# A local softmax whose exponentials run in parts of 64 columns on ScalarE, with the row maximum as bias and the sums collected by the same instructions

## The chip, the cores and the metric

The kernel runs on the 8 cores of one Trainium2 chip. Each core computes one piece of the sequence of one of two batch elements, with no exchange between cores: it recomputes the tokens in front of its piece that the local attention layers look back to. The metric is the device time of the slowest core in microseconds (us). Three runs of the kernel before gave a median of 437.24 us (436.73 to 442.06).

## The reference

The model is a small gated block: a wide cross-attention, a mixture of experts, a narrow cross-attention, and then six layers of local attention with a feed-forward part. Only the local attention's softmax is touched. Cut to that:

```
bq = q.reshape(b, h, nw, w, d)                 # w = 32 queries of a window
sim = einsum('bhwie,bhwje->bhwij', bq, bk2) * 8.0   # 64 keys: the window before and its own
sim = where(mask, -finfo.max, sim)
attn = softmax(sim, -1)                        # over 64 keys
out = einsum('bhwij,bhwje->bhwie', attn, bv2)
```

There are 16 heads of 64 numbers, and a softmax row is 64 keys long. Everything is float32.

## The kernel before, in words

The first 90 us compute the cross-attentions and the experts. Then `local_stage` works through 14 units, each one tile of 128 tokens in one layer. Thirteen of them are whole; one computes keys and values alone. Nine of the whole units attend in both blocks of 64 tokens and have **two groups** of scores; four attend in one block and have **one group**. That makes 22 groups. A group is one PSUM bank of 128 rows by 512 columns: 8 windows (`u`) of 64 keys side by side, each with its own row maximum and its own row sum. `SC[g]` is the bank of group `g`, `by_window` the view of it as 8 times 64.

The softmax of a group goes through three engines:

- TensorE writes the scores into `SC[g]` (`scores`, L1215);
- VectorE (DVE) takes 8 maxima (`row_max`, L1555), subtracts them from the bank into `probs` (`subtract_max`, L1561);
- ScalarE (ACT) takes the exponential of all 512 columns in place (`exp`, L1400);
- VectorE sums the 8 windows and inverts the sums (`invert`, L1565 and L1568);
- GpSimd (POOL) multiplies by the inverses (`normalise_probs`, L1703), and TensorE transposes the result (`transpose_probs`, L1224) for the product with the values (`attend`, L1248).

Each engine has its own order, written out by hand in a function `step(this, next)`: it finishes the attention and the feed-forward part of unit `this` while it projects, squares, rotates and normalises queries and keys of unit `next`. Nothing else reorders work, and engines meet through counting semaphores. Three places matter here:

- On ScalarE a step ends with `shift_x`, a table load (L1477, the table of the exponential) and `exp(next, 0)` if the unit has two groups. The following step begins with `exp` of the last group, and then come `square(next, 0..2)` (L1396) of the next unit's projections, and the copies of the transposed probabilities (L1413).
- On VectorE a step begins with `row_max`, `subtract_max` of the last group, `invert` of every group, and only then `rotate_cos` (L1498), `rotate_sin` (L1504) and `sum_squares` (L1512) of the next unit, which feed the root of the norms (up to L1540). `rotate_cos` also waits for the square of its piece (`squared`). In the same step, later, stand `row_max(next, 0)` and `subtract_max(next, 0)` of the next unit's first group, ahead of `hidden` (L1592) of the feed-forward part.
- On GpSimd a step begins with `normalise_probs` of every group, then `join` (L1689) and `normalise` (L1697) of the next unit's heads.

Of the kernel before, what the change touches and what calls it, by code (L numbers as in the profile page):

```python
# [19 lines left out]
ALU = mybir.AluOpType  # L20
ACT = mybir.ActivationFunctionType
AX = mybir.AxisListType.X
# [67 lines left out]
class Memory:  # L90
# [13 lines left out]
    def sem(self, name):  # L104
        return self.ctx.enter_context(self.nc.semaphore(name))
# [6 lines left out]
def need(eng, s, value):  # L112

    if value > 0:
        eng.wait_ge(s, value)
# [886 lines left out]
def local_buffers(mem):  # L1002

    lb = Weights()
    shelf = Shelf(mem, 0)
    lb.v_raw = shelf.put("v_raw", [P, 2, INNER])
    lb.v_win = shelf.put("v_win", [P, 2, INNER])
    lb.probs = shelf.put("probs", [P, 2, 8 * SEEN])
    lb.pT = shelf.put("pT", [P, 2, 512])
    lb.gel = shelf.put("gel", [P, FC, P])  # L1010
    assert shelf.offset == FRONT_AT
    lb.xs = shelf.put("xs", [P, P + 1])
    lb.kT = shelf.put("kT", [P, PAIRS, WIN + P])
    lb.qT = shelf.put("qT", [P, PAIRS, 4, HALF])
    lb.aT = shelf.put("aT", [P, PAIRS, P])
    lb.floor = shelf.put("floor", [P, HEADS])
    lb.factor = shelf.put("factor", [P, 2, 3, HEADS])
    lb.cos_l = shelf.put("cos_l", [P, 2, 2, HD])
    lb.sin_l = shelf.put("sin_l", [P, 2, 2, HD])
    lb.row_top = shelf.put("row_top", [P, 2, 8])  # L1020
    lb.rowsum = shelf.put("rowsum", [P, 2, 8])
    lb.rowinv = shelf.put("rowinv", [P, 2, 8])
    lb.mid = shelf.put("mid", [P, 2, D])
    lb.midb = shelf.put("midb", [P, D])
    lb.st = shelf.put("st", [P, 6])
    lb.mv = shelf.put("mv", [P, 2, 2])
    lb.lnr = shelf.put("lnr", [P, 2, 2])
    lb.xn = shelf.put("xn", [P, D])
    lb.xnT = shelf.put("xnT", [P, P])
    lb.hT = shelf.put("hT", [P, FC, P])  # L1030
    lb.squares = shelf.put("squares", [P, 4, 512])
    lb.kept = shelf.put("kept", [P, 4, 512])
    lb.turned = shelf.put("turned", [P, 4, 512])
    lb.heads = shelf.put("heads", [P, 4, 512])
    lb.magic = mem.sbuf("magic", [P, HEADS], I32)
    lb.band16 = mem.sbuf("band16", [P, TILES, 2, SEEN], BF16)
    lb.setup_done, lb.band_ready = mem.sem("setup_done"), mem.sem("band_ready")
    return lb

def local_stage(mem, w, lw, lb, f, x_all, x_in, ident, ident16, bank, gate, out, block):
# [14 lines left out]

    xs, squares, kept, turned, heads = lb.xs, lb.squares, lb.kept, lb.turned, lb.heads
    cos_l, sin_l, factor, qT, kT = lb.cos_l, lb.sin_l, lb.factor, lb.qT, lb.kT
    v_raw, v_win, probs, row_top, rowsum, rowinv = lb.v_raw, lb.v_win, lb.probs, lb.row_top, lb.rowsum, lb.rowinv
    pT, aT, mid, midb, st, mv, lnr = lb.pT, lb.aT, lb.mid, lb.midb, lb.st, lb.mv, lb.lnr  # L1060
    floor, magic, xn, xnT, gel, hT = lb.floor, lb.magic, lb.xn, lb.xnT, lb.gel, lb.hT
    minus_half, shift = f.minus_half[:, 0:1], lw.shift
# [16 lines left out]
    root_step = sem("root_step")  # L1079
    normed, normed_last, keys_kept, mid_done, xn_done, hidden_done, x_done = (  # L1080
        sem(n) for n in ("normed", "normed_last", "keys_kept", "mid_done", "xn_done", "hidden_done", "x_done"))
    summed, inverted = sem("summed"), sem("inverted")
    rotated, max_step, shifted = (sem(n) for n in ("rotated", "max_step", "shifted"))
    ln_step, ln_root, midb_done, tables_done, bias_ready = (
        sem("local_" + n) for n in ("ln_step", "ln_root", "midb_done", "tables_done", "bias_ready"))
    joined, probs_done = sem("joined"), sem("probs_done")
# [69 lines left out]
    def _(pe):  # L1156
# [70 lines left out]
        def attend(i, g):  # L1227

            pe.wait_ge(prob_copied, GROUPS[i] + g + 1)
            if g == 0:  # L1230
                pe.wait_ge(shifted, GROUPS[i + 1])
                need(pe, attn_copied, 2 * WHOLES[i])
                pe.wait_ge(v_placed, 16 * PLACES[i + 1])
            both = both_blocks(i)
# [126 lines left out]
    def _(act):  # L1361
# [34 lines left out]
            act.activation(squares[:, p, :], PIECE[p][:], ACT.Square).then_inc(squared, 1)  # L1396

        def exp(i, g):
            act.wait_ge(shifted, GROUPS[i] + g + 1)
            act.activation(probs[:, g, :], probs[:, g, :], ACT.Exp).then_inc(exp_done, 1)  # L1400

        def copy_values(n, c):
            act.wait_ge(v_out, 2 * n + c + 1)
# [84 lines left out]
    def _(dve):  # L1488
# [61 lines left out]
        def by_window(ap):  # L1550
            return ap.rearrange("p (u k) -> p u k", k=SEEN)

        def row_max(i, g):
            dve.wait_ge(score_out, GROUPS[i] + g + 1)
            dve.tensor_reduce(row_top[:, g, :], by_window(SC[g][:]), AX, ALU.max).then_inc(max_step, 1)  # L1555

        def subtract_max(i, g):
            dve.wait_ge(max_step, GROUPS[i] + g + 1)
            need(dve, prob_T, GROUPS[i])
            top = row_top[:, g, :].unsqueeze(2).broadcast_to([P, 8, SEEN])  # L1560
            dve.tensor_tensor(by_window(probs[:, g, :]), by_window(SC[g][:]), top, ALU.subtract).then_inc(shifted, 1)  # L1561

        def invert(i, g):
            dve.wait_ge(exp_done, GROUPS[i] + g + 1)
            dve.tensor_reduce(rowsum[:, g, :], by_window(probs[:, g, :]), AX, ALU.add).then_inc(summed, 1)  # L1565
            need(dve, probs_done, GROUPS[i])
            dve.wait_ge(summed, GROUPS[i] + g + 1)
            dve.reciprocal(rowinv[:, g, :], rowsum[:, g, :]).then_inc(inverted, 1)  # L1568

        def ln_stats(i):  # L1570
# [40 lines left out]
        def step(this, next):  # L1611
            if whole(this):
                g = GROUPS_OF(UNITS[this]) - 1
                row_max(this, g)
                subtract_max(this, g)
                invert(this, 0)
            if both_blocks(this):
                invert(this, 1)
# [37 lines left out]
                normalise_last(next)  # L1656
            if both_blocks(next):
                row_max(next, 0)
                subtract_max(next, 0)
            if whole(this):  # L1660
                hidden(this, 0)
                hidden(this, 1)
# [213 lines left out]
```

## Time and profile before

| what | value |
|---|---|
| median of three runs | 437.24 us |
| the profiled execution, its time | 436.5 us |
| its span on the slowest core | 434.7 us |
| TensorE matmul busy | 343.7 us, 79% |
| VectorE busy | 301.7 us, 69%, 790 instructions |
| ScalarE busy | 229.4 us, 53%, 443 instructions |
| GpSimd busy | 200.3 us, 46% |

Spans of the eight cores run from 428.1 to 434.7 us. The profiled execution is 0.7 us under the median and 1.8 us longer than its own span. Busy shares are averages over the whole program; what an edit is worth is read from the timeline of the stretch in which it stands, where the question is which work ends last before each engine goes on.

### The profile page before, as it was taken

To read this page: it belongs to the slowest core of one execution; us is meant where nothing else is said; L and a number is where in the kernel's file an instruction comes from. 1 tells how busy PE (TensorE), PEld (TensorE's weight loads), DVE (VectorE), ACT (ScalarE), POOL (GpSimd) and SP (SyncE) were. 2 spreads that over 40 slices of the span, in tenths; PEclk is the share of its full clock that TensorE was granted. 3 is DMA by queue.
4 is the path that set the end of the run, shared out by engine and by line. 5 is a ranking of instruction groups with operands and counts; after the bars stand their busy time and mean duration, and the time that the engine had idled before them with its cause. 6 is when DMAs were issued, how large, how long until landed. Compare 5 with 4: busy or idle time off the path is not lost.

```text
span 434.7 us, 9357 instructions; the slowest of 8 cores (428.1 to 434.7 us)
## 1 busy us (share of the span) xinstructions
PE 343.7 (79%) x3529; PEld 241.6 (56%) x3529; DVE 301.7 (69%) x790; ACT 229.4 (53%) x443; POOL 200.3 (46%) x226
## 2 busy tenths in 40 slices
PE   3977996983889988767888888878787878787674
PEld 3864763942556766424656556564556455554473
DVE  1456697568496966396979797958887797868502
ACT  1345413432456565535675766656476747664522
POOL 3463043536263736263737374653747374636200
PEclk9999887785588888868999999989999999998965
DMA  8859970001101050101010601052102410110100
GB/s 202 203 127 256 277 246 14 2 1 37 38 0 50 2 195 2 34 0 50 2 50 2 209 22 50 2 153 100 48 3 72 180 49 2 52 24 7 44 2 9
DMA packets 19479, 30.60 MB, mean 70 GB/s; under 512 B 6624, under 2 KB 13931, under 8 KB 18667
## 3 DMA queue, kind: packets, MB, share of 16 engines
q1 hardware_dynamic: 19347, 29.97, 24.3%
q8 instruction: 28, 0.46, 0.4%
q14 instruction: 16, 0.13, 0.1%
q10 hardware_dynamic: 88, 0.04, 0.0%
HBM read 22.04 MB, written 0.10 MB: 51 GB/s over the span
## 4 chain that ended last, share of the span: by engine, by line
PE 27%; POOL 25%; issue 25%; DVE 18%; ACT 2%; DMA 1%; POOLq 0%; SPq 0%; DVEq 0%; ACTq 0%
POOL heads L1689 12%; POOL heads L1697 5%; POOL probs L1703 5%; PE bank L1215 4%; PE bank L1285 2%; PE bank L433 2%; PE bank L1196 2%; PE bank L1300 2%; DVE xn_all L683 2%; PE bank L1292 2%; POOL lnr L1720 2%; DVE row_top L1555 1%; DVE probs L1561 1%; PE bank L381 1%; DMA s_wk<-in_L_xattn_W_K 1%
## 5 line engine op out<-in xcount | busy, mean ns | idle before, releaser
L1689 POOL TENSOR_TENSOR heads<-kept,turned 128x512 f32<-128x512 f32 x54 | 68.0, 1269 | 14.5 <-DVE turned L1504 14.5
L1697 POOL TENSOR_TENSOR heads<-heads,factor 128x512 f32<-128x512 f32 x41 | 48.7, 1202 | 53.1 <-DVE factor L1540 53.1
L1703 POOL TENSOR_TENSOR probs<-probs,rowinv 128x512 f32<-128x512 f32 x22 | 22.5, 1042 | 85.1 <-DVE rowinv L1568 85.1
L1175 PE MATMUL bank<-wqkv,xs 128*128 128x512 f32 x108 | 57.5, 659 | 1.8 <-ACT xs L1391 1.7
L1196 PE MATMUL bank<-ident,heads 128*128 128x128 f32 x216 | 36.3, 309 | 18.2 <-POOL heads L1697 18.1
L1196 PEld LDWEIGHTS bank<-ident,heads 128*128 128x128 f32 x216 | 27.8, 160 | 25.0 <-POOL heads L1697 24.9
L1498 DVE TENSOR_TENSOR kept<-bank,cos_l 128x512 f32<-128x512 f32 x54 | 37.0, 685 | 3.3 <-ACT squares L1396 3.3
L1555 DVE TENSOR_REDUCE row_top<-bank 128x8 f32<-128x512 f32 x22 | 15.2, 692 | 31.8 <-PE bank L1215 31.3
L1380 ACT COPY qT<-bank 64x512 f32<-64x512 f32 x52 | 30.1, 580 | 12.9 <-PE bank L1196 12.6
L1504 DVE TENSOR_TENSOR turned<-bank,sin_l 128x512 f32<-128x512 f32 x54 | 36.8, 681 | 0.0
L1512 DVE TENSOR_REDUCE factor<-squares 128x8 f32<-128x512 f32 x54 | 36.3, 675 | 0.0
L1396 ACT ACTIVATE squares<-bank 128x512 f32<-128x512 f32 x54 | 30.1, 597 | 10.2 <-PE bank L1175 9.7
L1181 PE MATMUL bank<-wqkv,xs 128*128 128x512 f32 x56 | 34.4, 700 | 0.9 <-DVE turned L1504 0.9
L1375 ACT COPY kT<-bank 128x512 f32<-128x512 f32 x28 | 16.4, 586 | 35.2 <-PE bank L1196 35.2
L1257 PEld LDWEIGHTS bank<-wo,aT 128*128 128x128 f32 x208 | 27.0, 209 | 11.2 <-ACT aT L1423 11.1
L1175 PEld LDWEIGHTS bank<-wqkv,xs 128*128 128x128 f32 x108 | 19.9, 206 | 20.1 <-issue 15.0
L1257 PE MATMUL bank<-wo,aT 128*128 128x128 f32 x208 | 29.1, 298 | 2.0 <-ACT aT L1423 1.2
L1224 PE MATMUL bank<-ident,probs 128*128 128x128 f32 x88 | 15.6, 304 | 16.8 <-POOL probs L1703 16.7
L1215 PEld LDWEIGHTS bank<-kT,qT 128*64 128x64 f32 x704 | 24.1, 147 | 7.1 <-issue 7.1
L1215 PE MATMUL bank<-kT,qT 128*64 128x64 f32 x704 | 27.3, 235 | 0.0
L1224 PEld LDWEIGHTS bank<-ident,probs 128*128 128x128 f32 x88 | 10.0, 147 | 29.5 <-POOL probs L1703 29.3
L1248 PEld LDWEIGHTS bank<-pT,v_win 64*64 64x64 f32 x768 | 20.9, 145 | 9.2 <-ACT pT L1413 8.7
(207 smaller groups left out, 762.0 us busy)
## 6 DMA issues: line engine op xcount, KB each, us to landing
wqkv<-in_L_ffn_Wqkv SPq DMA_DIRECT2D x6, 1536.0 KB, 9.3
v_win<-v_raw SPq DMA_DIRECT2D x21, 256.0 KB, 3.2
v_win<-v_raw SPq DMA_DIRECT2D x18, 128.0 KB, 3.1
w<-in_L_ffn_W SPq DMA_DIRECT2D x6, 341.0 KB, 8.5
w_ew<-in_L_ffn_ew SPq DMA_DIRECT2D x2, 512.0 KB, 5.5
w<-in_L_ffn_W SPq DMA_DIRECT2D x2, 384.0 KB
s_wk<-in_L_xattn_W_K SPq DMA_DIRECT2D x1, 512.0 KB, 5.8
s_wq<-in_L_xattn_W_Q SPq DMA_DIRECT2D x1, 512.0 KB, 7.5
```

The costliest lines, as they stand in the source:

```text
L1175: pe.matmul(PIECE[p][:], xs[:, 0:P], wqkv[:, layer % 2, first:first + 512], start=True, stop=True).then_inc(qk_out, 1)
L1181: pe.matmul(VALUES[c][:], xs[:, 0:P], wqkv[:, UNITS[n][0] % 2, first:first + 512], start=True, stop=True).then_inc(v_out, 1)
L1196: ins = pe.transpose(TR[p % 2][:, P * k:P * k + P], heads[:, p, P * k:P * k + P], ident[:])
L1215: ins = pe.matmul(sc[HALF * half:HALF * half + HALF, SEEN * u:SEEN * u + SEEN], qT[:, pair, 2 * block + half, :], kT[:, pair, first:first ...
L1257: ins = pe.matmul(MX[1][:, 0:D], aT[:, k, :], wo[:, UNITS[i][0], k, :], start=(k == 0), stop=(k == PAIRS - 1))
L1380: ins = act.copy(qT[rows, pairs, :, WIN * h:WIN * h + WIN], src)
L1498: dve.tensor_tensor(by_head(kept[:, p, :]), by_head(PIECE[p][:]), table, ALU.mult)
L1504: dve.tensor_tensor(halves(turned[:, p, :]), halves(PIECE[p][:])[:, :, ::-1, :], table, ALU.mult)\
L1512: dve.tensor_reduce(factor[:, p // 2, 0, cols], by_head(squares[:, p, :]), AX, ALU.add).then_inc(root_step, 1)
L1689: pool.tensor_tensor(heads[:, p, :], kept[:, p, :], turned[:, p, :], ALU.add).then_inc(joined, 1)
L1697: pool.tensor_tensor(h, h, r, ALU.mult).then_inc(normed, 1)
L1703: pool.tensor_tensor(p, p, r, ALU.mult).then_inc(probs_done, 1)
```

## The change

The exponential of a group becomes eight ScalarE instructions of 64 columns. Each reads its window straight from the scores' PSUM bank, adds the negated row maximum as a per-row bias, writes `probs`, and gives the sum of its 64 results as a second output. VectorE keeps the maximum (now negated in the same instruction) and the reciprocal; the subtraction and the sum of every group are gone from it. The waits follow: `exp` waits for the maximum (`max_step`), for the transposes of the unit before (`prob_T`) and for its reciprocals (`inverted`); `row_max` waits for the unit before's exponentials; `attend` waits for `exp_done` where it waited for `shifted`.

```diff
-            act.wait_ge(shifted, GROUPS[i] + g + 1)
-            act.activation(probs[:, g, :], probs[:, g, :], ACT.Exp).then_inc(exp_done, 1)
+            act.wait_ge(max_step, GROUPS[i] + g + 1)
+            need(act, prob_T, GROUPS[i])
+            need(act, inverted, GROUPS[i])
+            for u in range(8):
+                cols = slice(SEEN * u, SEEN * u + SEEN)
+                ins = act.activation(probs[:, g, cols], SC[g][:, cols], ACT.Exp, bias=minus_top[:, g, u:u + 1],
+                                     accum_out=rowsum[:, g, u:u + 1])
+            ins.then_inc(exp_done, 1)
...
         def row_max(i, g):
             dve.wait_ge(score_out, GROUPS[i] + g + 1)
-            dve.tensor_reduce(row_top[:, g, :], by_window(SC[g][:]), AX, ALU.max).then_inc(max_step, 1)
-
-        def subtract_max(i, g):
-            dve.wait_ge(max_step, GROUPS[i] + g + 1)
-            need(dve, prob_T, GROUPS[i])
-            top = row_top[:, g, :].unsqueeze(2).broadcast_to([P, 8, SEEN])
-            dve.tensor_tensor(by_window(probs[:, g, :]), by_window(SC[g][:]), top, ALU.subtract).then_inc(shifted, 1)
+            need(dve, exp_done, GROUPS[i])
+            dve.tensor_reduce(minus_top[:, g, :], by_window(SC[g][:]), AX, ALU.max, negate=True).then_inc(max_step, 1)
 
         def invert(i, g):
             dve.wait_ge(exp_done, GROUPS[i] + g + 1)
-            dve.tensor_reduce(rowsum[:, g, :], by_window(probs[:, g, :]), AX, ALU.add).then_inc(summed, 1)
             need(dve, probs_done, GROUPS[i])
-            dve.wait_ge(summed, GROUPS[i] + g + 1)
             dve.reciprocal(rowinv[:, g, :], rowsum[:, g, :]).then_inc(inverted, 1)
...
             if g == 0:
-                pe.wait_ge(shifted, GROUPS[i + 1])
+                pe.wait_ge(exp_done, GROUPS[i + 1])
```

ScalarE's order at the border of two steps, for a unit with two groups, before (`probs` are the exponentials, `squares` the next unit's, `xs` its shifted input):

```order
L1388 COPY xs<-xs 64x1
L1389 COPY xs<-bank 64x128
L1391 COPY xs<-bank 64x128
L1477 ACT_TABLE_LOAD
L1400 ACTIVATE probs<-probs 128x512 x2
L1396 ACTIVATE squares<-bank 128x512 x2
L1413 COPY pT<-bank 128x512 x2
```

and with the change:

```order
L1388 COPY xs<-xs 64x1
L1389 COPY xs<-bank 64x128
L1391 COPY xs<-bank 64x128
L1483 ACT_TABLE_LOAD
L1404 ACTIVATE probs,rowsum<-bank,minus_top 128x64 x16
L1396 ACTIVATE squares<-bank 128x512 x2
L1419 COPY pT<-bank 128x512 x2
```

Two instructions have become sixteen at the same place, between the table load and the squares.

VectorE's order around the same border, from the first group's maximum to the first rotation of the next unit, before:

```order
L1555 TENSOR_REDUCE row_top<-bank 128x8
L1561 TENSOR_TENSOR probs<-bank,row_top 128x512
L1592 SCALAR_TENSOR_TENSOR hT<-bank,bias,gel 128x128 x2
L1592 SCALAR_TENSOR_TENSOR hT<-bank,bias,gel 85x128
L1600 SCALAR_TENSOR_TENSOR xn_all<-bank,valid,midb 128x128
L1555 TENSOR_REDUCE row_top<-bank 128x8
L1561 TENSOR_TENSOR probs<-bank,row_top 128x512
L1565 TENSOR_REDUCE rowsum<-probs 128x8
L1568 RECIPROCAL rowinv<-rowsum 128x8
L1565 TENSOR_REDUCE rowsum<-probs 128x8
L1568 RECIPROCAL rowinv<-rowsum 128x8
L1498 TENSOR_TENSOR kept<-bank,cos_l 128x512
```

and with the change:

```order
L1562 TENSOR_REDUCE minus_top<-bank 128x8
L1591 SCALAR_TENSOR_TENSOR hT<-bank,bias,gel 128x128 x2
L1591 SCALAR_TENSOR_TENSOR hT<-bank,bias,gel 85x128
L1599 SCALAR_TENSOR_TENSOR xn_all<-bank,valid,midb 128x128
L1562 TENSOR_REDUCE minus_top<-bank 128x8
L1567 RECIPROCAL rowinv<-rowsum 128x8 x2
L1504 TENSOR_TENSOR kept<-bank,cos_l 128x512
```

Four instructions of 512 columns are gone, and nothing else has changed its place.

## Rows read from the trace of the kernel before

**Rows 1.** The page, part 1: busy us (share of the span) and instructions of each engine.

```profile
PE 343.7 (79%) x3529; PEld 241.6 (56%) x3529; DVE 301.7 (69%) x790; ACT 229.4 (53%) x443; POOL 200.3 (46%) x226
```

**Rows 2.** The page, part 4: the chain that ended last, shares of the span by line.

```profile
POOL heads L1689 12%; POOL heads L1697 5%; POOL probs L1703 5%; PE bank L1215 4%; PE bank L1285 2%; PE bank L433 2%; PE bank L1196 2%; PE bank L1300 2%; DVE xn_all L683 2%; PE bank L1292 2%; POOL lnr L1720 2%; DVE row_top L1555 1%; DVE probs L1561 1%; PE bank L381 1%; DMA s_wk<-in_L_xattn_W_K 1%
```

**Rows 3.** Waits from 200 to 400 us: us in total, times, longest.

```profile
POOL probs L1703 <- DVE rowinv L1568: 56.2, 9, 7.7
POOL heads L1697 <- DVE factor L1540: 33.8, 17, 3.2
```

**Rows 4.** Timeline, two-group border: start us, us, engine line op [idle before <-releaser].

```profile
247.00 1.28 ACT L1477 ACT_TABLE_LOAD   x1
247.62 0.69 DVE L1555 TENSOR_REDUCE row_top<-bank 128x8 f32<-128x512 f32 x1 [1.80 <-PE bank L1215]
248.30 1.40 ACT L1400 ACTIVATE probs<-probs 128x512 f32<-128x512 f32 x2
248.34 0.69 DVE L1561 TENSOR_TENSOR probs<-bank,row_top 128x512 f32<-128x512 f32 x1
...
249.72 1.57 ACT L1396 ACTIVATE squares<-bank 128x512 f32<-128x512 f32 x3
...
249.87 0.63 DVE L1565 TENSOR_REDUCE rowsum<-probs 128x8 f32<-128x512 f32 x1
250.03 1.04 POOL L1703 TENSOR_TENSOR probs<-probs,rowinv 128x512 f32<-128x512 f32 x1 [5.98 <-DVE rowinv L1568]
250.61 0.20 DVE L1568 RECIPROCAL rowinv<-rowsum 128x8 f32<-128x8 f32 x1
250.74 0.69 DVE L1498 TENSOR_TENSOR kept<-bank,cos_l 128x512 f32<-128x512 f32 x1
```

**Rows 5.** Timeline around the first group's subtraction, same step.

```profile
243.06 0.83 PE L1292 MATMUL bank<-xnT,w 128*128 128x128 f32 x6
243.13 0.69 DVE L1561 TENSOR_TENSOR probs<-bank,row_top 128x512 f32<-128x512 f32 x1
...
243.93 0.86 DVE L1592 SCALAR_TENSOR_TENSOR hT<-bank,bias,gel 128x128 f32<-128x128 f32 x3
```

**Rows 6.** Timeline, one-group border.

```profile
293.47 1.28 ACT L1477 ACT_TABLE_LOAD   x1
...
294.01 0.69 DVE L1555 TENSOR_REDUCE row_top<-bank 128x8 f32<-128x512 f32 x1 [1.73 <-PE bank L1215]
...
297.05 0.69 DVE L1498 TENSOR_TENSOR kept<-bank,cos_l 128x512 f32<-128x512 f32 x1
```

**Rows 7.** Timeline, the border whose first exponential ran early, and the last one.

```profile
201.16 0.63 ACT L1400 ACTIVATE probs<-probs 128x512 f32<-128x512 f32 x1
...
205.25 0.69 DVE L1498 TENSOR_TENSOR kept<-bank,cos_l 128x512 f32<-128x512 f32 x1
...
407.07 0.63 ACT L1400 ACTIVATE probs<-probs 128x512 f32<-128x512 f32 x1
...
409.76 2.04 POOL L1703 TENSOR_TENSOR probs<-probs,rowinv 128x512 f32<-128x512 f32 x2 [7.12 <-DVE rowinv L1568]
```

**Rows 8.** Timeline of ScalarE: short instructions back to back, without and with a bias.

```profile
21.34 0.23 ACT L606 COPY s_kT<-bank 128x77 f32<-128x77 f32 x1
21.46 0.27 ACT L606 COPY s_wqT<-bank 128x128 f32<-128x128 f32 x1
...
243.26 0.87 ACT L1438 ACTIVATE gel<-bank,bias 128x128 f32<-128x128 f32 x3 [1.70 <-PE bank L1285]
```

**Rows 9.** ScalarE's groups by form, whole span: xcount, busy us, mean ns of one.

```profile
L1413 ACT COPY pT<-bank 128x512 f32<-128x512 f32 x22 | 12.9, 586 | 14.7 <-PE bank L1224 14.7
...
L1388 ACT COPY xs<-xs 64x1 f32<-64x1 f32 x14 | 2.6, 188 | 7.2 <-PE bank L1162 7.1
...
L581 ACT COPY s_pT<-bank 128x128 f32<-128x128 f32 x3 | 0.8, 268 | 0.3 <-PE bank L424 0.2
```

**Rows 10.** Windows: stretch, us, busy of five engines, then the granted clock.

```profile
137.50:161.20 23.70, 22.18 (x273) 15.54 (x274) 18.46 (x49) 15.32 (x29) 12.74 (x14) 0.81 0.21 65
...
225.00:247.60 22.60, 19.13 (x273) 13.28 (x272) 18.93 (x48) 15.01 (x29) 12.71 (x14) 1.00 0.20 64
```

More of the change, by code:

```diff
@@ L1019, in local_buffers @@
     lb.sin_l = shelf.put("sin_l", [P, 2, 2, HD])
-    lb.row_top = shelf.put("row_top", [P, 2, 8])
+    lb.minus_top = shelf.put("minus_top", [P, 2, 8])
     lb.rowsum = shelf.put("rowsum", [P, 2, 8])
@@ L1058, in local_stage @@
     cos_l, sin_l, factor, qT, kT = lb.cos_l, lb.sin_l, lb.factor, lb.qT, lb.kT
-    v_raw, v_win, probs, row_top, rowsum, rowinv = lb.v_raw, lb.v_win, lb.probs, lb.row_top, lb.rowsum, lb.rowinv
+    v_raw, v_win, probs, minus_top, rowsum, rowinv = lb.v_raw, lb.v_win, lb.probs, lb.minus_top, lb.rowsum, lb.rowinv
     pT, aT, mid, midb, st, mv, lnr = lb.pT, lb.aT, lb.mid, lb.midb, lb.st, lb.mv, lb.lnr
@@ L1081, in local_stage @@
         sem(n) for n in ("normed", "normed_last", "keys_kept", "mid_done", "xn_done", "hidden_done", "x_done"))
-    summed, inverted = sem("summed"), sem("inverted")
-    rotated, max_step, shifted = (sem(n) for n in ("rotated", "max_step", "shifted"))
+    inverted = sem("inverted")
+    rotated, max_step = sem("rotated"), sem("max_step")
     ln_step, ln_root, midb_done, tables_done, bias_ready = (
@@ L1614, in step @@
                 row_max(this, g)
-                subtract_max(this, g)
                 invert(this, 0)
@@ L1658, in step @@
                 row_max(next, 0)
-                subtract_max(next, 0)
             if whole(this):
```

## The prediction

> **What bounds the kernel now.** I read the busy shares first, and they do not decide it: VectorE is at 69%, ScalarE at 53%, and no engine is full [rows 1]. The chain of waits comes next: it runs through many short pieces on GpSimd, TensorE and VectorE, with the heads' additions, the probabilities, the scores and the row maximum in it [rows 2]. So the local stage is a ring of dependent steps, and what counts is the latency from one to the next. The waits name the two places where GpSimd starves: it waits 56.2 us for the reciprocals of the row sums and 33.8 us for the factors of the norms, between 200 and 400 us alone [rows 3]. Both are fed by VectorE's in-order queue.
>
> The timeline of one border shows the ring at the place of the change [rows 4]. ScalarE's table load ends at 248.28 and the two exponentials run from 248.30 to 249.70; the squares start at 249.72. VectorE takes the second group's maximum from 247.62, subtracts, sums twice, inverts twice, and starts the next unit's first rotation at 250.74. From there it works nearly without a gap to the factors for which GpSimd waits. **The start of that rotation is my measuring point**: whatever moves it moves the rest of the step.
>
> **What is removed.** Per group VectorE loses a subtraction of 0.69 us and a sum of 0.63 to 0.69 us, about 29.7 us of its busy time over 22 groups [rows 4]. That is not the gain. The subtraction of a first group stands ahead of the feed-forward product, but that product starts at 243.93, just behind TensorE's matmuls, which end at 243.89; without the subtraction it waits for those [rows 5]. I give this nothing, and with TensorE as cover gone it would be worth at most 0.1 us, as the subtraction ends at 243.82. The removed pieces at the border count only through the measuring point.
>
> **What is added: the price c of one window.** ScalarE had one exponential per group and now issues eight, 176 in all. The trace has no exponential of 64 columns and no instruction that gives a sum, so I bound c, the time from one such instruction to the next. Three activations with a bias and 128 columns take 0.87 us together, one alone about 0.36, so the next starts 0.256 us after the last [rows 8]. Copies of 512 and of 128 columns take 0.586 and 0.268 us, so 64 columns fewer are 0.053 us less [rows 9]. That makes c = 0.20 us if the sum costs nothing. If the sum is read out by an instruction of its own that overlaps nothing, c is the whole activation (0.36 − 0.05 = 0.31) and the smallest ScalarE instruction of the trace, 0.188 us for one column [rows 9], together 0.50 us. The other end comes from the first copy of 77 columns, behind which the next started after 0.12 us [rows 8]: c = 0.12 if neither bias nor sum cost anything when instructions follow each other. I take c = 0.30: the bias is in the 0.20 that a row shows for just this kind of instruction, and a short readout that overlaps its neighbours should add about 0.10, between the 0.12 − 0.064 = 0.056 that the short copy costs beyond its 77 columns and the 0.188 of a whole one.
>
> By the Trainium skill (ScalarE: Activation LUTs, "What ACT_TABLE_LOAD costs") an activation with a bias column takes about 280 ns plus 0.833 ns per element, and neighbours overlap by about 93 ns. For 128 columns that makes 0.294 us from start to start, where the trace has 0.256; for 64 columns it makes 0.24, and with the 0.10 for the sum the total below would be +35 us and not +28.
>
> **Each kind of border, with the measuring point.** The last exponential of a border still has about 0.11 us to run when another could start (0.36 − 0.256), the first square then takes 0.60, and VectorE starts 0.03 later: 0.74 us after the slots of the exponentials.
>
> - Two groups behind a table load, seven times. Exponentials start at 248.30 as before, since the first group's maximum is long there and the second is ready at 248.31. The rotation starts at 248.30 + 16c + 0.74 where it was 250.74: **16c − 1.70**.
> - The border at 202 us, where the first exponential ran early because no table was loaded: 201.16 + 16c + 0.74 against 205.25 [rows 7]: **16c − 3.35**.
> - One group, four times. The maximum ends at 294.70, the table load at 294.75 [rows 6], so the exponentials start at 294.76 instead of waiting for the subtraction: 294.76 + 8c + 0.74 against 297.05: **8c − 1.55**.
> - The last border has no next unit; its point is the start of GpSimd's second multiplication, before at 410.76 (the two end at 411.80 and one takes 1.04) [rows 4, 7]. Now 407.07 + 16c + 0.14 for the end and the semaphore + 0.28 for the reciprocal: **16c − 3.27**.
>
> The sum is (7 × 16 + 16 + 4 × 8 + 16)c − (7 × 1.70 + 3.35 + 4 × 1.55 + 3.27) = **176c − 24.7 us**. With c = 0.30 it is 52.8 − 24.7 = +28.1 us. The break-even is c = 0.14.
>
> The other path of the step is later by less: GpSimd's second multiplication starts at 248.30 + 16c + 0.42 where it was at 251.07, which is 16c − 2.35, and the transposes, copies and matmuls behind it follow. Squares and copies queue behind the sixteen exponentials on ScalarE, and that is counted, since the rotation waits for the square. The added waits cost nothing: the transposes and reciprocals of the unit before are a step old, and TensorE's new wait for the exponentials stands behind its wait for the copied probabilities. No DMA moves.
>
> **The number.** The profiled execution took 436.5 us with a span of 434.7, 0.7 under the median of the runs. 436.5 + 28.1 = 464.6, and about 465 against a median of 437.24.
>
> **Rivals.**
>
> - *The sum is free*, c = 0.20: 10.5 us more, 448. For it: the front's short ScalarE instructions overlap each other. Against: the instruction has a second output with its own address, and a write of its own must go somewhere. 10%.
> - *The sum is read by an instruction that overlaps nothing*, c = 0.50: 63.3 us more, 500. For it: the exponentials and the squares behind them do not overlap at all in the trace (249.70 to 249.72, [rows 4]), so kinds that alternate may not. Against: the short copies of the front overlap. 10%.
> - *The other side: short exponentials follow each other as fast as short copies*, c = 0.12: 176 × 0.12 − 24.7 = −3.6 us, 433, no change that can be told; it decides from c under 0.14, and at 0.09 the gain would pass 2%. The place is the sixteen slots between table load and squares. For it: one start-to-start distance of 0.12 [rows 8], and VectorE is the busier engine of the two. Against: 0.256 for three biased activations. 5%, with 1% for a real gain. The Trainium skill (Perfetto Trace Analysis, "Optimizing Scalar/DVE Operations") states this side as advice: if VectorE is saturated, moving work to ScalarE may make sense, and breaking up instructions may let dependent work finish sooner. The one-group border bears out that the path gets shorter by an instruction; the price of the parts is what speaks against it.
> - *TensorE's clock falls with its longer pauses.* It was granted 0.81 in one two-group step of 23.7 us and 1.00 in another of 22.6 [rows 10]; the steps behind 202 us, ten of them, would be some 1.1 us longer each, 476 in all. 5% beside the forecast.
>
> The forecast, c between 0.25 and 0.40 (19.3 to 45.7 us more, 456 to 483), has 70%. The range of 8 in 10 is **452 to 485**: it takes that case, the case of the clock, and the nearer part of the free sum. About 2% (9 us) is what a measurement here can tell from no change; that is c under 0.19. So faster 1%, the same 5%, slower 94%.
>
> **What would show it.** ScalarE's exponentials per two-group border should last near 4.9 us where two took 1.40; the squares and the rotation should start 3.1 us later after the table load; VectorE's busy time should drop by some 30 us while its waits grow by more; a one-group border should lengthen by about 0.85 us. The prediction is wrong if c lies below 0.25 or above 0.40, if the rotation no longer moves with the squares, or if the steps lengthen by much more or less than the borders.

## The result

The changed kernel took 471.99 us in the median (468.37 to 475.46, 4 runs) against 436.99 us for the kernel before (436.71 to 442.06, 4 runs): **1.069 times the time, 95% interval 1.058 to 1.081**, slower. The forecast was 465 us in a range of 452 to 485. Two later measurements on other chips gave 1.081 (1.078 to 1.085) and 1.075 (1.071 to 1.079). Two of the four runs of the changed kernel, at 474.11 and 475.46 us, were slowed by a lower clock on one half of the chip; they are in the median and left out of the ratio, and the other two took 468.37 and 469.87 us.

The page of the changed kernel's profiled execution (468.37 us), its span, part 1 and the clock row of part 2 (40 slices of the span, the granted share of TensorE's full clock in tenths):

```profile
span 466.5 us, 9664 instructions; the slowest of 8 cores (456.5 to 466.5 us)
PE 363.2 (78%) x3529; PEld 255.8 (55%) x3529; DVE 272.4 (58%) x746; ACT 266.2 (57%) x773; POOL 201.3 (43%) x226
PEclk9999887865777877877899999889889888797857
```

and the clock row of the kernel before:

```profile
PEclk9999887785588888868999999989999999998965
```

VectorE lost 29.3 us of busy time [rows 1], as the edit meant it to, and ScalarE gained 36.8 us and 330 instructions. That is 154 more exponentials and 176 instructions that the source does not name. Part 5 of the page shows both, and the two waits that grew:

```profile
L1700 POOL TENSOR_TENSOR probs<-probs,rowinv 128x512 f32<-128x512 f32 x22 | 22.9, 1042 | 104.5 <-DVE rowinv L1567 104.5
...
L1404 ACT ACTIVATE probs<-bank,minus_top 128x64 f32<-128x64 f32 x176 | 52.2, 345 | 2.9 <-DVE minus_top L1562 2.6
...
L1224 PE MATMUL bank<-ident,probs 128*128 128x128 f32 x88 | 18.1, 340 | 36.4 <-POOL probs L1700 36.3
L1404 ACT ACTIVATION_READ_ACCUMULATOR probs<-bank,minus_top 128x1 f32 x176 | 42.1, 239 | 0.0
...
L1567 DVE RECIPROCAL rowinv<-rowsum 128x8 f32<-128x8 f32 x22 | 4.5, 203 | 48.8 <-ACT probs L1404 48.8
```

The second output of each exponential is an instruction of its own, a readout of 128x1. VectorE's reciprocals now wait 48.8 us for ScalarE where before VectorE summed, and TensorE's matmuls stand idle 36.3 us ahead of the probabilities' transposes, twice the 16.7 us of before.

The timeline of one two-group border, to be laid beside [rows 4]. First ScalarE, with the sixteen pairs between table load and squares:

```profile
261.27 1.28 ACT L1483 ACT_TABLE_LOAD   x1
262.57 0.31 ACT L1404 ACTIVATE probs<-bank,minus_top 128x64 f32<-128x64 f32 x1
262.78 0.19 ACT L1404 ACTIVATION_READ_ACCUMULATOR probs<-bank,minus_top 128x1 f32 x1
262.87 0.30 ACT L1404 ACTIVATE probs<-bank,minus_top 128x64 f32<-128x64 f32 x1
263.07 0.20 ACT L1404 ACTIVATION_READ_ACCUMULATOR probs<-bank,minus_top 128x1 f32 x1
...
266.91 0.40 ACT L1404 ACTIVATE probs<-bank,minus_top 128x64 f32<-128x64 f32 x1
267.11 0.30 ACT L1404 ACTIVATION_READ_ACCUMULATOR probs<-bank,minus_top 128x1 f32 x1
267.20 1.66 ACT L1396 ACTIVATE squares<-bank 128x512 f32<-128x512 f32 x3
```

Then the other engines over the same stretch:

```profile
261.88 0.69 DVE L1562 TENSOR_REDUCE minus_top<-bank 128x8 f32<-128x512 f32 x1 [1.80 <-PE bank L1215]
265.07 0.20 DVE L1567 RECIPROCAL rowinv<-rowsum 128x8 f32<-128x8 f32 x1 [2.50 <-ACT probs L1404]
265.36 1.04 POOL L1700 TENSOR_TENSOR probs<-probs,rowinv 128x512 f32<-128x512 f32 x1 [7.04 <-DVE rowinv L1567]
...
266.45 0.66 PE L1224 MATMUL bank<-ident,probs 128*128 128x128 f32 x4 [1.84 <-POOL probs L1700]
267.44 0.20 DVE L1567 RECIPROCAL rowinv<-rowsum 128x8 f32<-128x8 f32 x1 [2.16 <-ACT probs L1404]
...
267.92 0.69 DVE L1504 TENSOR_TENSOR kept<-bank,cos_l 128x512 f32<-128x512 f32 x1 [0.28 <-ACT squares L1396]
...
268.82 0.65 PE L1224 MATMUL bank<-ident,probs 128*128 128x128 f32 x4 [1.71 <-POOL probs L1700]
```

From the first exponential (262.57) to the squares (267.20) are 4.63 us for 16 windows: **c = 0.289 us**, 0.20 from an exponential to its readout and 0.09 from there to the next exponential. The border, from the last maximum to the rotation, takes 6.04 us where it took 3.12 [rows 4].

**Where the 31.9 us of span went.** I cut both timelines of the slowest core at the same two marks of each step: the start of the last maximum and the start of the rotation (for the last border, of GpSimd's second multiplication). The pieces add up to the difference of the spans:

| piece | before, us | after, us | difference |
|---|---|---|---|
| up to the first maximum | 114.08 | 113.25 | −0.8 |
| two-group borders, seven | 3.10 to 3.13 each | 5.63 to 6.04 each | +19.7 |
| one-group borders, four | 2.96 to 3.04 each | 3.71 to 3.73 each | +2.8 |
| early border at 202 us | 3.10 | 4.54 | +1.4 |
| last border | 3.39 | 4.86 | +1.5 |
| twelve stretches between borders | 256.3 | 264.4 | +8.1 |
| behind the last border | 23.9 | 23.2 | −0.8 |

So the borders give 25.4 us and the rest 6.5. The instructions between the borders are the same in both kernels. Their shortest durations are the same too (19.62 and 19.24 us in several stretches of both), but some are longer: the one from 393 us takes 21.16 where it took 19.23. Windows of the changed kernel from one last maximum to the next, both with a two-group border (stretch, us, busy of five engines, the granted clock, the share of the DMA engines, GB/s):

```profile
261.90:287.50 25.60, 19.28 (x273) 13.40 (x273) 16.57 (x44) 18.43 (x59) 12.78 (x14) 1.00 0.18 64
...
387.20:414.40 27.20, 21.95 (x240) 15.23 (x240) 15.02 (x43) 18.50 (x59) 12.83 (x14) 0.81 0.12 30
```

All eight cores of both executions show the same link. Of the twelve stretches between borders, leave out the last and the one that holds the step with keys alone: 160 remain. In 75 of them the granted clock was 1.00, and each of these lasts as long as the shortest of its place, to 0.03 us. All 65 that are more than 0.1 us longer than that had a clock of 0.92 or less. The reverse does not hold: some stretches at 0.91 are as short as those at 1.00, presumably where nothing waited for TensorE while it was slow. What makes the clock fall, and whether the change has a part in it, became the main question for the experiments, beside the price of c.

### The profile page after: what moved, and what is told of

Same layout as the page of the kernel before. It is cut to its first block, busy times and chain, and to the rows that moved or that the text cites. A ratio compares the mean times of both kernels' runs of the same rounds, so it can differ in the third digit from the quotient of the medians.

```text
span 466.5 us, 9664 instructions; the slowest of 8 cores (456.5 to 466.5 us)
## 1 busy us (share of the span) xinstructions
PE 363.2 (78%) x3529; PEld 255.8 (55%) x3529; DVE 272.4 (58%) x746; ACT 266.2 (57%) x773; POOL 201.3 (43%) x226
## 4 chain that ended last, share of the span: by engine, by line
issue 25%; PE 23%; POOL 23%; DVE 15%; ACT 11%; DMA 1%; POOLq 0%; SPq 0%; DVEq 0%; ACTq 0%
POOL heads L1686 11%; ACT probs L1404 6%; POOL heads L1694 5%; POOL probs L1700 4%; PE bank L1215 3%; PE bank L1285 2%; PE bank L1196 2%; PE bank L433 2%; DVE xn_all L683 2%; PE bank L1292 2%; DVE turned L1510 2%; DMA s_wk<-in_L_xattn_W_K 1%; POOL lnr L1717 1%; DVE factor L1518 1%; DVE kept L1504 1%
## 5 line engine op out<-in xcount | busy, mean ns | idle before, releaser
L1175 PE MATMUL bank<-wqkv,xs 128*128 128x512 f32 x108 | 63.1, 714 | 1.8 <-ACT xs L1391 1.7
L1404 ACT ACTIVATE probs<-bank,minus_top 128x64 f32<-128x64 f32 x176 | 52.2, 345 | 2.9 <-DVE minus_top L1562 2.6
L1224 PE MATMUL bank<-ident,probs 128*128 128x128 f32 x88 | 18.1, 340 | 36.4 <-POOL probs L1700 36.3
L1404 ACT ACTIVATION_READ_ACCUMULATOR probs<-bank,minus_top 128x1 f32 x176 | 42.1, 239 | 0.0
L1181 PE MATMUL bank<-wqkv,xs 128*128 128x512 f32 x56 | 39.6, 798 | 0.9 <-DVE turned L1510 0.9
L1257 PEld LDWEIGHTS bank<-wo,aT 128*128 128x128 f32 x208 | 32.4, 241 | 12.6 <-ACT aT L1429 10.5
L1224 PEld LDWEIGHTS bank<-ident,probs 128*128 128x128 f32 x88 | 11.4, 166 | 49.3 <-POOL probs L1700 49.3
L1510 DVE TENSOR_TENSOR turned<-bank,sin_l 128x512 f32<-128x512 f32 x54 | 36.8, 681 | 0.0
L1518 DVE TENSOR_REDUCE factor<-squares 128x8 f32<-128x512 f32 x54 | 36.3, 676 | 0.0
L1257 PE MATMUL bank<-wo,aT 128*128 128x128 f32 x208 | 33.2, 327 | 1.8 <-ACT aT L1429 1.2
L1562 DVE TENSOR_REDUCE minus_top<-bank 128x8 f32<-128x512 f32 x22 | 15.2, 691 | 32.4 <-PE bank L1215 32.0
L1248 PEld LDWEIGHTS bank<-pT,v_win 64*64 64x64 f32 x768 | 25.8, 180 | 14.1 <-issue 9.7
L1567 DVE RECIPROCAL rowinv<-rowsum 128x8 f32<-128x8 f32 x22 | 4.5, 203 | 48.8 <-ACT probs L1404 48.8
```

The source lines that it names most:

```text
L1175: pe.matmul(PIECE[p][:], xs[:, 0:P], wqkv[:, layer % 2, first:first + 512], start=True, stop=True).then_inc(qk_out, 1)
L1181: pe.matmul(VALUES[c][:], xs[:, 0:P], wqkv[:, UNITS[n][0] % 2, first:first + 512], start=True, stop=True).then_inc(v_out, 1)
L1257: ins = pe.matmul(MX[1][:, 0:D], aT[:, k, :], wo[:, UNITS[i][0], k, :], start=(k == 0), stop=(k == PAIRS - 1))
L1404: ins = act.activation(probs[:, g, cols], SC[g][:, cols], ACT.Exp, bias=minus_top[:, g, u:u + 1], accum_out=rowsum[:, g, u:u + 1])
L1510: dve.tensor_tensor(halves(turned[:, p, :]), halves(PIECE[p][:])[:, :, ::-1, :], table, ALU.mult)\
L1518: dve.tensor_reduce(factor[:, p // 2, 0, cols], by_head(squares[:, p, :]), AX, ALU.add).then_inc(root_step, 1)
```

## The experiments

"Theory A" is the law of the prediction: borders lengthen by n times c, less what VectorE no longer does, and c is a biased activation plus a readout. "Theory H" is that TensorE's clock falls because its pauses at the borders are longer now, and that this gives the rest.

**1. Parts without the sums.** The eight exponentials stay; VectorE sums again.

```diff
-                ins = act.activation(..., bias=minus_top[:, g, u:u + 1], accum_out=rowsum[:, g, u:u + 1])
+                ins = act.activation(..., bias=minus_top[:, g, u:u + 1])
...
+            dve.tensor_reduce(rowsum[:, g, :], by_window(probs[:, g, :]), AX, ALU.add).then_inc(summed, 1)
```

> The changed kernel without the second output: eight exponentials of 64 columns with the maximum as bias, but the 8 sums of a group taken by VectorE as before. The changed kernel's slot of one window is 0.289 us from start to start (16 windows in 4.63 us). Theory A (the slot is 0.20 us for the biased activation and 0.09 us for a readout instruction that overlaps it): the slots fall to 0.20 us, a two-group border ends at the last sum and not at the square, 16 x 0.197 - 1.43 = +1.7 us against the kernel before, and the total is 7 x 1.7 + 0.2 + 4 x 0.3 + 0.6 = +14 us, about 451 us. Rival B (the readout hides under the next activation and the slot is the activation's own): slots stay 0.29 us and the kernel is no faster than the changed one, 470 us or more. Rival C (the readout is what costs): slots of about 0.12 us, 440 us or less.

Measured: 459.83 us against 434.69, ratio 1.060 (1.055 to 1.065). ScalarE's timeline at a two-group border (slowest core):

```profile
279.62 3.38 ACT L1404 ACTIVATE probs<-bank,minus_top 128x64 f32<-128x64 f32 x16
282.78 1.69 ACT L1396 ACTIVATE squares<-bank 128x512 f32<-128x512 f32 x3
```

Sixteen slots take 3.16 us, 0.198 each: the readout adds 0.09 us a window, and rivals B and C fall. The borders are 5.02 us (+1.9, expected +1.7), 3.42 (+0.4, expected +0.3) and 3.52 (+0.4); with the first two at +1.7 each and the last at +0.8 that makes 15.7 us. The total is +25, though. The stretches between borders, without the last, sum to 246.4 us on the slowest core against 236.0 before (eleven of them), at a mean clock of 0.865. My expectation of 451 left that out again.

**2. Parts of 128 columns.** Four exponentials for a group. A part now spans two windows, so the bias is a constant (`floor`, −1e-24) and the scale 0; VectorE's maximum stays. The output is not the reference's, and only the time is of interest.

```diff
-            for u in range(8):
-                cols = slice(SEEN * u, SEEN * u + SEEN)
-                ins = act.activation(probs[:, g, cols], SC[g][:, cols], ACT.Exp, bias=minus_top[:, g, u:u + 1],
+            for u in range(4):
+                cols = slice(128 * u, 128 * u + 128)
+                ins = act.activation(probs[:, g, cols], SC[g][:, cols], ACT.Exp, scale=0.0, bias=floor[:, u:u + 1],
```

> The changed kernel with four exponentials of 128 columns for each group in place of eight of 64 (constant bias and scale 0, four sums of two windows each, so the output is not the reference's; VectorE's maximum stays). Theory A: a slot is 0.15 us + 0.83 ns a column + 0.09 us for the readout, 0.35 us here, and the borders follow n x c: seven two-group borders 8 x 0.349 - 1.70 = +1.1 us, four one-group borders -0.15 us, the early one -0.2, the last -0.5: +6 us, about 443 us. Rival D (the time goes with the columns read from PSUM, not with the count of instructions): about 470 us as before. Rival E (half of the loss is somewhere else than in the slots, as in the waits): above 452 us.

Measured: 440.68 us against 434.69, ratio 1.016 (1.012 to 1.021), 6.0 us more where 6 were expected. ScalarE's timeline:

```profile
244.90 0.37 ACT L1404 ACTIVATE probs<-bank,floor 128x128 f32<-128x128 f32 x1
245.16 0.19 ACT L1404 ACTIVATION_READ_ACCUMULATOR probs<-bank,floor 128x1 f32 x1
245.26 0.36 ACT L1404 ACTIVATE probs<-bank,floor 128x128 f32<-128x128 f32 x1
```

Over the eight pairs of the border the slot is 0.344 us (expected 0.35), the borders are 4.10 (+1.0) and 2.76 us (−0.3). The same 512 columns in half as many instructions cost under a fifth as much: the price is in the count (against rival D), and the slots carry it (against E). That the total met the sum this closely is partly luck: the sum had no term for the clock, and the cores' clock, 0.902 to 0.926, was about the 0.91 to 0.94 of the kernel before on this chip.

**3. One part of 512 columns.** The same edit with one exponential and one sum for a group.

> The changed kernel with one exponential of 512 columns for each group (constant bias and scale 0, one sum, so the output is not the reference's). It shows what taking the subtraction and the sums from VectorE would be worth at the smallest price on ScalarE. Theory A: slot 0.67 us, two-group borders -0.35 us, one-group -0.88 us, the early one -1.0, the last -1.35: -8 us, about 429 us. Rival F (VectorE's 30 us of removed work are the bound): 420 us or less. Rival G (the removed work was hidden): 435 to 439 us.

Measured: 423.71 us, ratio 0.976 (0.973 to 0.980), 11.0 us less. The slot is 0.67 us, as expected. The two-group border takes 2.65 us (−0.47, expected −0.35) and the one-group border 2.03 (−1.0, expected −0.9). The borders together are 9.6 us shorter (mean of the eight cores). Theory A gets sign and cause, and is 3 us short in size. VectorE's 30 us were not the bound (F); about a third of them stood on the path, which G denied. This is what relieving VectorE could bring if ScalarE's side were nearly free. Its output is not the softmax, so it is no candidate.

**4. Filler in TensorE's pause, changed kernel.**

```diff
         def transpose_probs(i, g):
+            pe.wait_ge(head_copied, PIECES[i + 1] - 1 + g)
+            for k in range(12 if g == 0 else 0):
+                pe.transpose(TR[g][:, P * (k % 4):P * (k % 4) + P], ident[:], ident[:])
             pe.wait_ge(probs_done, GROUPS[i] + g + 1)
-            pe.wait_ge(head_copied, PIECES[i + 1] - 1 + g)
```

The extra transposes write into the bank that the real ones overwrite; the wait for that bank moves ahead of them.

> The changed kernel with 12 extra transposes of the identity on TensorE in the pause ahead of the probabilities' transposes (into the bank that those overwrite), some 1.3 us of work in a pause of up to 1.9 us. The slot law gives +26 us of the changed kernel's +32; theory H puts the other 6 us on TensorE's clock, since steps of 27.2 us stand at a granted clock of 0.81 and the same steps of 25.6 at 1.00. If the clock falls for the longer pauses, the filler holds it at 0.95 or more and the time falls to 463 to 467 us. Rival I (the clock falls for another reason, as the power that TensorE takes): the clock stays at 0.88 or falls further, and the time is 470 us or more. Rival J (the other 6 us are waits that no clock moves): clock up, time the same.

Measured: 461.60 us against 434.69, ratio 1.063 (1.058 to 1.068), mean clock of the cores 0.894 to 0.920 where the changed kernel had 0.833 to 0.904. Both came near theory H's numbers and inside neither: the time lies under the expected 463 to 467 us, and no core reached the clock of 0.95. The changed kernel was not measured beside it, so experiments 9 to 11 repeat it with that control.

**5. The changed kernel again**, on the chip of 6 and 7.

> The changed kernel unchanged, on the chip of the two kernels below, so that the fillers have their control. Theory H (the borders give +26 us, the rest is TensorE's clock): ratio to the kernel before 1.06 to 1.075, mean granted clock of the cores near 0.88, borders of 6.04, 4.54 and 3.72 us as before on every core.

Measured: 472.95 us against 437.15, ratio 1.081 (1.078 to 1.085), above the expected 1.075. Six of the eight cores had a clock of 0.81 to 0.83; the other two had 0.864 and 0.897. The mean is 0.835, and 0.88 was expected: theory H had the direction and not the size. The borders are 6.04, 4.55 and 3.72 us on the core at 0.808 and on the core at 0.897, to 0.01 us (the first two of the two-group borders are 5.65 and 5.83): so these borders do not depend on the clock, and the stretches do.

**6. Filler in the kernel before**, 6 transposes.

> The kernel before with 6 extra transposes of the identity (0.66 us) in the pause of 0.8 to 1.6 us ahead of the probabilities' transposes. Theory H: the kernel before loses some time to the clock too; the stretches from rotation to next maximum sum to 236 us on its slowest core where the shortest of each kind would give 232, so a filler that holds the clock gains up to 4 us: ratio 0.99 to 1.00. Rival I (the filler itself costs power or delays the transposes): ratio above 1.00.

Measured: 438.34 us against 437.15, ratio 1.002 (0.999 to 1.005). No gain: before the change, filling this pause does nothing that can be told, and the up to 4 us that theory H allowed did not come. What clock the kernel before loses, it loses elsewhere; its longest excess in this run's slowest core is in the step with keys alone.

**7. Filler in the kernel of experiment 1.**

> The kernel of parts without the sum, with 12 extra transposes of the identity in the pause. It took 459.8 us where the borders account for +15 us, and its stretches between borders sum to 246 us on the slowest core against 236 before, at a granted clock of 0.865: some 10 us for the clock. Theory H: with the pause filled the clock is 0.90 or more and the time falls to 450 to 455 us. Rival I: time stays at 458 us or more.

Measured: 452.45 us against 437.15, ratio 1.034 (1.028 to 1.039), where experiment 1 had 1.060. Six cores had a clock of 0.916 to 0.942 (two of 0.87). In the profiled executions, the twelve stretches between borders sum to 264.4 us in experiment 1 and 255.2 us here (mean of the eight cores; 256.7 in the kernel before), while the borders stay at 56.1 and 55.9 us. The two were measured on different chips. That the total now agrees with the borders' +15.7 us is partly luck, as the kernel before has lost clock in it too.

**8. A split that should pay: halves in the one-group units of the kernel before.**

```diff
+            if not both_blocks(i):
+                for h in range(2):
+                    cols = slice(256 * h, 256 * h + 256)
+                    dve.tensor_tensor(by_window(probs[:, g, cols]), by_window(SC[g][:, cols]), top, ALU.subtract)...
...
+                act.activation(probs[:, g, 0:256], probs[:, g, 0:256], ACT.Exp).then_inc(half_exp, 1)
+                act.wait_ge(shifted, GROUPS[i] + g + 1)
+                act.activation(probs[:, g, 256:512], probs[:, g, 256:512], ACT.Exp).then_inc(exp_done, 1)
```

> The kernel before with the one group of a one-group unit (four of them) taken in two halves of 256 columns: subtraction, exponential and sum of a half each, so that the three engines' steps overlap. Law of the borders: max ends at M; half subtractions end at M + 0.40 and 0.79, half exponentials at 0.90 and 1.27, sums at 1.3 and 1.7, the rotation at M + 1.9 where it was M + 2.35. That is 0.45 us for each of four borders, -1.8 us or a ratio of 0.996. Rival: the added instructions and waits eat it, ratio 1.000 or above.

Measured: 436.77 us against 437.15, ratio 0.999 (0.996 to 1.002): no difference that can be told. The timeline of one such border:

```profile
292.26 0.69 DVE L1565 TENSOR_REDUCE row_top<-bank 128x8 f32<-128x512 f32 x1 [1.80 <-PE bank L1219]
...
294.77 0.20 DVE L1589 RECIPROCAL rowinv<-rowsum 128x8 f32<-128x8 f32 x1
295.06 1.04 POOL L1730 TENSOR_TENSOR probs<-probs,rowinv 128x512 f32<-128x512 f32 x1 [5.97 <-DVE rowinv L1589]
295.25 0.69 DVE L1508 TENSOR_TENSOR kept<-bank,cos_l 128x512 f32<-128x512 f32 x1 [0.28 <-issue]
```

The reciprocal starts 2.51 us behind the maximum's start where it was 2.91, so the overlap gives its 0.40 us. The rotation starts at 2.99 where it was 3.04: VectorE then stands 0.28 us for something that the profile calls issue. What that is stays open. The four split borders take 2.62, 3.00, 3.00 and 3.02 us where they took 2.96, 3.03, 3.03 and 3.03. One two-group border, which the edit does not touch, takes 3.47 us in every core where it took 3.12, so all borders together sum to 40.3 us as before. That is why the time did not move; why that one border grew is open.

**9, 10, 11. The changed kernel, with one pause filled, and with both**, side by side on one chip. The edit of 11 is `range(12)` for both groups.

> The changed kernel unchanged, in one call and on one chip with its two fillers. Ratio 1.06 to 1.09 by the calls before; borders of 6.04, 4.54 and 3.72 us.

> The changed kernel with 12 extra transposes in the first pause, beside its control. Theory H (the part of the loss that the borders do not give is TensorE's clock, which falls after the longer pauses): 5 to 11 us under the control and a mean clock higher by 0.03 or more. Rival I (the clock has nothing to do with the pauses): within 2 us of the control.

> The changed kernel with 12 extra transposes ahead of each group's transposes, so that the pause between the first and the second group's is filled too. Theory H: the clock rises a little more and the time lies 1 to 4 us under the kernel with one filler, towards the +26 us of the borders alone. Rival I: equal to or above the kernel with one filler, since the second filler adds work.

| kernel | median us | ratio to before (437.57) | clock of the cores |
|---|---|---|---|
| changed | 470.68 | 1.075 (1.071 to 1.079) | 0.816 to 0.904 |
| one pause filled | 463.85 | 1.060 (1.057 to 1.064) | 0.856 to 0.924 |
| both pauses filled | 457.35 | 1.044 (1.040 to 1.048) | 0.880 to 0.953 |

Spans and mean granted clocks of three cores, first without a filler:

```profile
core 1: 460.9 us, clock 0.902
core 2: 467.9 us, clock 0.816
core 6: 457.9 us, clock 0.904
```

and with both pauses filled:

```profile
core 1: 448.5 us, clock 0.952
core 2: 458.5 us, clock 0.880
core 6: 449.7 us, clock 0.950
```

The fillers take 6.8 and then another 6.5 us off. They do no useful work and shorten no border: the last five two-group borders take 6.03 to 6.07 us in all three kernels. (The early border takes 4.5 to 4.6 us in some cores and 3.7 to 3.9 in others, in each of the three; why is open.) Cut into pieces, the profiled executions show where the time went (us, mean of the eight cores; the kernel before is the one of the first sections, from another chip):

| piece | before | changed | one pause filled | both filled |
|---|---|---|---|---|
| up to the first maximum | 111.5 | 110.5 | 111.5 | 110.5 |
| all borders | 40.3 | 65.8 | 65.9 | 65.9 |
| twelve stretches between them | 256.7 | 262.9 | 258.7 | 254.2 |
| behind the last border | 23.9 | 23.6 | 24.0 | 20.3 |

The first filler works in the stretches alone, and gives back two thirds of what they had lost. The second brings the stretches below those of the kernel before, and takes 3.7 us off behind the last border. There the kernel before loses clock as well. Windows of that end, in the kernel before (its slowest core), in the changed kernel and with both pauses filled (core 6 of both):

```profile
410.80:434.70 23.90, 15.30 (x177) 13.07 (x177) 3.22 (x11) 6.14 (x10) 2.33 (x5) 0.58 0.02 5
434.10:457.90 23.80, 14.25 (x173) 12.51 (x173) 3.22 (x11) 6.03 (x10) 2.37 (x4) 0.57 0.02 5
429.30:449.70 20.40, 12.02 (x184) 10.66 (x182) 3.22 (x11) 5.90 (x10) 2.37 (x4) 0.83 0.02 6
```

The clock rises from 0.57 to 0.83 and the same work is 3.4 us shorter. This is theory H. Its second step is larger than the 1 to 4 us that I expected, because I had not counted what the kernel before loses itself. Rival I falls. A filler shortens the pause and adds TensorE work at once; which of the two the clock follows, these runs do not separate.

**12. Eight parts in place, without bias and sum**, in the kernel before.

```diff
-            act.activation(probs[:, g, :], probs[:, g, :], ACT.Exp).then_inc(exp_done, 1)
+            for u in range(8):
+                cols = slice(SEEN * u, SEEN * u + SEEN)
+                ins = act.activation(probs[:, g, cols], probs[:, g, cols], ACT.Exp)
+            ins.then_inc(exp_done, 1)
```

> The kernel before with its exponential of 512 columns in eight parts of 64, in place in SBUF, without bias and without a second output; VectorE subtracts and sums as before. It prices the bare count of instructions. Theory A: a slot is 0.12 to 0.15 us (0.053 for the columns and 0.06 to 0.09 fixed), 16 slots are 2.2 us where two took 1.4, and a two-group border grows by 0.8 to 1.1 us: +8 to +10 us in all. Rival: the bias column is free and the slot is 0.20 us as with it, +15 us.

Measured: 450.23 us against 437.57, ratio 1.029 (1.025 to 1.032). The slots:

```profile
276.37 2.44 ACT L1402 ACTIVATE probs<-probs 128x64 f32<-128x64 f32 x16
```

One lasts 0.24 us, so fifteen starts lie in 2.20 us, 0.147 each, and the two-group border is 4.08 us, +0.96: both as expected. The total of +12.7 is again above the +9.9 of the borders (expected 8 to 10), with cores between 0.863 (446.5 us) and 0.936 (440.6 and 439.6 us).

## Why the prediction was right, and where it fell short

- **What bounds the kernel.** Held. The rotation is the point that moves the step: between it and the next maximum the shortest stretches are 19.62 us before and after, to 0.01.
- **What is removed.** The first group's subtraction was put at nothing, and the unchanged 19.62 us agree: it stood in such a stretch. About 30 us less VectorE work brought 11.0 us, and that only with ScalarE's side almost free (experiment 3).
- **The price c.** Taken as 0.30, measured as 0.289. Its parts are 0.147 for a bare part in place (experiment 12), 0.198 with a bias and read from PSUM (1; 0.20 was assumed), 0.289 with the readout (the changed kernel). The readout is an instruction of its own that overlaps its neighbours: it adds 0.09 where 0.10 was assumed. That it overlaps was reasoned; that the size came within 0.01 is partly luck, as the rows had only bounded it between 0.056 and 0.188. The rival of a free sum and the rival of a readout that overlaps nothing are both excluded by those slots. An estimate from the Trainium skill's figure for a biased activation (ScalarE: Activation LUTs, "What ACT_TABLE_LOAD costs") puts the slot without the sum at 0.24 us; the trace has 0.198, with PSUM as the source.
- **The borders.** 176c − 24.7 with the measured c is 26.2 us; measured 25.4. By kind: 16c − 1.70 = 2.93 against 2.92 (in the first two, 2.53, the exponentials start 0.3 us behind the start of the maximum and not 0.7, which the sum did not tell apart); 8c − 1.55 = 0.77 against 0.7; the early one 1.3 against 1.4; the last 1.4 against 1.5.
- **The step that missed: "The number" took the rest of the step as unmoved.** TensorE's clock stood among the rivals, at 5% and +11 us, beside the forecast and outside the sum. It belongs into the sum. On the slowest core the stretches between the borders took 8.1 us more, 6.5 with the two ends; the stretches' mean over the eight cores grew by 4.5 us in the profiled execution of the result and by 6.2 in that of experiment 9. The forecast stood closer than its terms: the borders came out 2.7 us under its 28.1 and the rest 6.5 over, which makes 468.4 instead of 464.6. The later medians are 470.7 and 473.0. Where the rival put every step at 1.1 us, some steps lost nothing and others up to 2.8 us (22.36 us against 19.61 in one place), so the rival's total was near and its price of a step was not. The granted clock fell in this kernel, with pauses of 1.84 and 1.71 us ahead of the two groups' transposes; filling the first brought 6.8 us back, filling both 13.3. A long pause alone does not decide it: behind the very border shown above, this core's next stretch ran at 1.00. The pauses of the kernel before are these, in TensorE's timeline at the border of [rows 4]:

```profile
251.13 0.66 PE L1224 MATMUL bank<-ident,probs 128*128 128x128 f32 x4 [0.78 <-POOL probs L1703]
...
252.13 0.66 PE L1224 MATMUL bank<-ident,probs 128*128 128x128 f32 x4 [0.34 <-POOL probs L1703]
```

  What spoke for the rival was in the trace of the kernel before: clocks of 0.874 to 0.929 over cores that run the same program, so some of their time was already spent at the lower level.
- **The other side.** Short exponentials did not follow each other at 0.12 us. The Trainium skill (Perfetto Trace Analysis, "Optimizing Scalar/DVE Operations") says that breaking up instructions may let work finish sooner where ScalarE or VectorE is not saturated but holds up other engines. Experiment 8 agrees for the piece that it split, whose reciprocal came 0.40 us sooner, but nothing was visible in the time, and eight parts cost 12.7 us even in their cheapest form (12), 9.9 of it in the borders.

No kernel with the reference's output was measurably faster than the kernel before. What is shown by experiments: the slot's price with and without the readout, and that the fillers in TensorE's pauses raise the clock and take time off in the changed kernel, where a shorter one did nothing in the kernel before. What the traces show beside it: a stretch between borders is longer only where the clock was lower. What stays open: why the clock falls in one step and not in the next, and whether it follows the pause or the amount of work.

## What to carry to other kernels

Price an instruction that is cut into n parts by its start-to-start distance times n, from rows of the same engine with the same kind of operands, and add a slot for every second output: here 0.05 us of columns came with 0.24 us of fixed cost. Taking a tenth of an engine's busy time away (29.3 of 301.7 us) is worth only what the next engine to finish leaves, so replay the border with the new durations before believing a busy share. And where cores of one program show different granted clocks, a longer pause of TensorE can have a price beyond its own length.

## What the runs showed of the hardware that I had not expected

- In an unbroken series of exponential and readout pairs, starts stay 0.29 us apart, but each record is about 0.006 us longer than the one before: exponentials grow from 0.31 to 0.40 us, readouts from 0.19 to 0.30, and the squares behind them had a mean of 0.650 us over the program instead of 0.597. The ends fall behind the starts by about 0.1 us over 16 pairs. With 128 columns the growth is there too (0.37 to 0.40 over eight pairs). So the mean of such records overstates the price, and the distance of the starts gives it.
- A busy TensorE that does nothing useful made a kernel 2.8% faster: 470.68 to 457.35 us with 12 extra transposes for each group, and the clock of most cores from 0.82 to 0.90 up to 0.95.
